# Moving finished batches of an attention stage to the next stage's token tiles inside the attention's loop

## The edit

As soon as a batch's sum is in `x[:, b, :]`, SyncE copies it on chip into the rows of `acc` that it belongs to (one or two pieces, as a batch can cross a tile's border). VectorE takes a tile's statistics at head 7, two batches after the batch that ends the tile. A tile's moves are counted on one of four semaphores, and a move into tile k waits until tile k - 4 has been measured. The gate and a small mask are loaded at the start of the attention. The store to and the load from `x3` are gone, and `tokens_block` begins with the aggregation.

```diff
+def token_pieces(b):
+    pieces, t = [], b * S
+    while t < (b + 1) * S:
+        k, p = t // P, t % P
+        n = min(P - p, (b + 1) * S - t)
+        pieces.append((slice(t - b * S, t - b * S + n), k, slice(p, p + n)))
+        t += n
+    return pieces
 ...
+        def tiles_ended(b):
+            return [k for k in range(TT) if (k * P + P - 1) // S == b]
+        def moves(k):
+            return sum(t % 4 == k % 4 and t <= k for b in range(NB) for _, t, _ in token_pieces(b))
 ...
             sp.dma_start(w_raw[:, :, :], wv_dram).then_inc(wv_loaded, 16)
+            sp.dma_start(gate[:, :, :], gate_dram).then_inc(loaded, 16)
+            sp.dma_start(lower[:, :], lower_dram.partition_broadcast(P)).then_inc(loaded, 16)
+
+            def move(b):
+                sp.wait_ge(x_ready, b + 1)
+                for rows, k, of_k in token_pieces(b):
+                    if k >= 4:
+                        sp.wait_ge(measured, k - 3)
+                    sp.dma_start(acc[of_k, k, :], x[rows, b, :]).then_inc(moved[k % 4], 16)
+
             for b in range(-1, NB):
                 if exists(b + 1):
                     swap_q(b + 1)
 ...
                 for c in range(NCH):
                     if exists(b + 1):
                         stack_k(b + 1, c)
+                if exists(b - 1):
+                    move(b - 1)
+            move(NB - 1)
 ...
-            pool.wait_ge(loaded, 48)
+            pool.wait_ge(loaded, 80)
 ...
+            def measure(k):
+                dve.wait_ge(moved[k % 4], 16 * moves(k))
+                nc.vector.bn_stats(acc_stats[:, k, :], acc[:, k, :]).then_inc(measured, 1)
 ...
                     if h >= 6 and exists(b + 1):
                         evacuate_v(b + 1, h - 6)
+                    if h == 7:
+                        for k in tiles_ended(b - 2):
+                            measure(k)
+            for k in tiles_ended(NB - 1):
+                measure(k)
 ...
-            pe.wait_ge(loaded, 48)
+            pe.wait_ge(loaded, 80)
 ...
 (tokens_block)
-        @block.sync
-        def _(sp):
-            sp.dma_start(x3_dram.rearrange("(b s) d -> s b d", s=S), x[:, :, :]).then_inc(x_loaded, 16)
-            sp.dma_start(gate[:, :, :], gate_dram).then_inc(loaded, 16)
-            sp.dma_start(lower[:, :], lower_dram.partition_broadcast(P)).then_inc(loaded, 16)
-            sp.wait_ge(x_loaded, 16)
-            sp.dma_start(acc[:, :, :], x3_dram.rearrange("(t p) d -> p t d", p=P)).then_inc(x_loaded, 16)
 ...
-            dve.wait_ge(x_loaded, 32)
-            for k in range(TT):
-                nc.vector.bn_stats(stats[:, k, :], acc[:, k, :]).then_inc(stats_done, 1)
-            dve.wait_ge(stats_done, TT)
-            variances(nc, dve, TT, stats, mv, sd, stats_done, TT, var_ready)
+            variances(nc, dve, TT, stats, mv, sd, stats_done, 0, var_ready)
```

More of the change, by code:

```diff
@@ L707, in _, with attention1_block @@
                         side_free = (x_ready, b)
-def attention1_block(nc, x, ident, stats, alpha, slot, ys_dram, ctx_dram, wq_dram, wk_dram, wv_dram, wo_dram, bo_dram):
+def token_pieces(b):
[6 more added lines that the diff above has]
+    return pieces
+def attention1_block(nc, x, ident, stats, alpha, slot, ys_dram, ctx_dram, wq_dram, wk_dram, wv_dram, wo_dram, bo_dram,
+                     acc, acc_stats, gate, gate_dram, lower, lower_dram):
     H, DK, NCH = 8, 64, 4
@@ L760, in attention1_block @@
         gathered = [m.sem(f"gathered{j}") for j in three]
+        moved = [m.sem(f"moved{j}") for j in range(4)]
+        measured = m.sem("measured")
         ctx_loaded = [m.sem(f"ctx_loaded{j}") for j in two]
@@ L1746, in _, with tokens_block @@
             peeled(nc.tensor, N_ST, tile)
-def tokens_block(nc, x, acc, x_s, comb, ident, x3_dram, gate_dram, lower_dram):
+def tokens_block(nc, acc, x_s, comb, ident, stats, gate, lower):
     R = 4
@@ L1754, in tokens_block @@
         m = Memory(nc, ctx, "tk")
-        gate = m.sb("gate", [P, DC, E1])
-        lower = m.sb("lower", [P, G1 * G1])
-        stats = m.sb("stats", [P, TT, 6])
         mv = m.sb("mv", [P, TT, 2])
@@ L1775, in tokens_block @@
         ps_l = [m.ps(f"ps_l{j}") for j in range(2)]
-        (loaded, x_loaded, stats_done, var_ready, sd_ready, xn_ready, t_done, high_ready,
+        (stats_done, var_ready, sd_ready, xn_ready, t_done, high_ready,
          low_ready, l_done, l_ready, score_ready, chain) = (
-            m.sem(n) for n in ("loaded", "x_loaded", "stats_done", "var_ready", "sd_ready",
+            m.sem(n) for n in ("stats_done", "var_ready", "sd_ready",
                                "xn_ready", "t_done", "high_ready", "low_ready", "l_done", "l_ready",
@@ L1799, in link @@
                 dve.wait_ge(chain, links[0])
-            dve.wait_ge(x_loaded, 32)
-            for k in range(TT):
-                nc.vector.bn_stats(stats[:, k, :], acc[:, k, :]).then_inc(stats_done, 1)
-            dve.wait_ge(stats_done, TT)
-            variances(nc, dve, TT, stats, mv, sd, stats_done, TT, var_ready)
+            variances(nc, dve, TT, stats, mv, sd, stats_done, 0, var_ready)
             dve.wait_ge(sd_ready, 1)
             nc.vector.reciprocal(rstd[:, :], sd[:, :]).then_inc(stats_done, 1)
-            dve.wait_ge(stats_done, TT + 2)
+            dve.wait_ge(stats_done, 2)
             for k in range(TT):
@@ L1822, in _ @@
             dve.wait_ge(score_ready, 1)
-            dve.wait_ge(loaded, 32)
             link(nc.vector.tensor_reduce(group[:, :, :], score[:, :, :].rearrange("p t (g e) -> p t g e", g=G1),
@@ L1883, in _ @@
         def _(pe):
-            pe.wait_ge(loaded, 32)
             def logits(k):
@@ L2073, in program @@
     ys_dram = nc.dram_tensor("sorted_out", [SLOTS, D], F32).ap()
-    x3_dram = nc.dram_tensor("x3", [T, D], F32).ap()
     q_dram = nc.dram_tensor("q_parts", [2, D, T], F32).ap()
@@ L2093, in program @@
             experts0_block(nc, weights, ident, xs_dram, ys_dram, a["affine"], a["b2"])
+        acc = m.sb("acc", [P, TT, D])
+        acc_stats = m.sb("acc_stats", [P, TT, 6])
+        gate = m.sb("gate", [P, DC, E1])
+        lower = m.sb("lower", [P, G1 * G1])
         attention1_block(nc, x, ident, stats, alpha, slot, ys_dram, a["ctx"], a["wq1"], a["wk1"], a["wv1"], a["wo1"],
-                         a["bo1"])
-        acc = m.sb("acc", [P, TT, D])
+                         a["bo1"], acc, acc_stats, gate, a["gate"], lower, a["lower"])
         x_s = [m.sb(f"x_s{i}", [P, DC, T], F32R) for i in range(2)]
         comb = m.sb("comb", [P, E1 + 1, TT])
-        tokens_block(nc, x, acc, x_s, comb, ident, x3_dram, a["gate"], a["lower"])
+        tokens_block(nc, acc, x_s, comb, ident, acc_stats, gate, lower)
         experts1_block(nc, acc, x_s, comb, a["we1"], a["out"].rearrange("b s d -> (b s) d"))
```

## The program it belongs to

```python
x = x + xattn0(layernorm(x), ctx)       # 16 heads
x = x + ffn0(layernorm(x))              # 8 experts, one for each token
x = x + xattn1(layernorm(x), ctx)       # 8 heads of 64, 361 keys in each batch
x = x + ffn1(layernorm(x))              # 32 experts, top 8 by group, and a shared one

def ffn1(flat):                         # flat: [3200, 256]
    scores = sigmoid(flat @ gate_w.T)
    topk_w, topk_i = group_topk(scores)             # 4 of 8 groups, then 8 of 32 experts
    ...
    return sum over experts of combine * (silu(flat @ wg.T) * (flat @ wu.T)) @ wd.T
```

## Where the time went without the edit

| what | before |
|---|---|
| time, median of 3 runs | 2715.89 us (2714.36 to 2718.18) |
| the profiled execution's own time | 2715.38 us |
| its span in the trace | 2713.6 us |
| busy share of PE / DVE / ACT / POOL | 87% / 62% / 43% / 51% |

### Its profile

One profiled execution on the slowest core, in us unless ns is written; L12 is line 12 of the kernel. 1 busy time (PEld: TensorE's weight loads), 2 busy tenths in 40 slices (PEclk: granted clock), 3 DMA queues, 4 the chain that ended last, 5 costly groups with the idle time before them and its releaser, 6 DMA issues. The chain is left out here.

```text
span 2713.6 us, 52486 instructions
## 1 busy us (share of the span) xinstructions
PE 2370.4 (87%) x18157; PEld 2106.7 (78%) x18157; DVE 1686.4 (62%) x3875; ACT 1163.0 (43%) x2307; POOL 1388.2 (51%) x1255
## 2 busy tenths in 40 slices
PE   4399999997178885999999999548999999999999
PEld 2278888886168885888888888447999999999998
DVE  6477777776456764667676676364555555555555
ACT  1155555554156662555555555222333333333332
POOL 2444444443547674777877777323334333333433
PEclk9699999997589997999999999858999999999999
DMA  3355555542245452323323222200000000000001
GB/s 108 103 117 116 121 115 119 114 103 90 90 169 195 173 202 88 86 71 72 73 71 77 70 70 61 86 24 30 12 17 17 12 17 12 17 17 12 17 12 49
DMA packets 142806, 205.11 MB, mean 76 GB/s; under 512 B 43237, under 2 KB 123949, under 8 KB 137005
## 3 DMA queue, kind: packets, MB, share of 16 engines
q1 hardware_dynamic: 123116, 167.00, 22.4%
q0 software_dynamic: 19520, 35.91, 4.8%
HBM read 109.76 MB, written 26.87 MB: 50 GB/s over the span
## 5 line engine op out<-in xcount | busy, mean ns | idle before, releaser
L1970 POOL TENSOR_TENSOR e_hid_s<-e_hid,e_hid_s 128x512 fp32r<-128x512 f32 (+1 forms) x231 | 271.5, 1175 | 537.8 <-ACT e_hid_s L2030 537.8
L1999 DVE TENSOR_TENSOR e_hid<-e_sg,e_ps_u 128x512 f32<-128x512 f32 (+1 forms) x231 | 145.6, 630 | 386.0 <-ACT e_sg L2023 320.6
L865 POOL TENSOR_SCALAR a_prob<-a_prob,a_row_inv 100x361 f32<-100x361 f32 x256 | 307.1, 1201 | 138.4 <-DVE a_row_inv L913 130.8
L61 PE MATMUL e_ps_g<-all_x_s,e_w_s 128*128 128x512 f32 (+1 forms) x1386 | 325.9, 370 | 31.0 <-POOL e_w_s L1962 31.0
L1983 DVE SCALAR_TENSOR_TENSOR all_acc<-e_ps_d,e_wt,all_acc 128x256 f32<-128x256 f32 x825 | 343.1, 476 | 1.2 <-PE e_ps_d L61 1.2
L61 PEld LDWEIGHTS e_ps_d<-e_w_s,e_hid_s 128*128 128x128 f32 x2475 | 325.3, 190 | 11.9 <-POOL e_hid_s L1970 1.8
L61 PE MATMUL e_ps_d<-e_w_s,e_hid_s 128*128 128x256 f32 x2475 | 332.7, 283 | 1.3 <-POOL e_hid_s L1970 1.3
L61 PE MATMUL e_ps_u<-all_x_s,e_w_s 128*128 128x512 f32 (+1 forms) x1386 | 321.2, 367 | 0.0
L436 DVE TENSOR_REDUCE a_neg_max<-a_ps_e 100x1 f32<-100x361 f32 x512 | 248.1, 526 | 70.8 <-PE a_ps_e L619 70.0
L61 PEld LDWEIGHTS e_ps_g<-all_x_s,e_w_s 128*128 128x128 f32 x1386 | 241.5, 190 | 54.5 <-POOL e_w_s L1962 31.1
L61 PEld LDWEIGHTS e_ps_u<-all_x_s,e_w_s 128*128 128x128 f32 x1386 | 254.0, 188 | 31.7
(11 more groups left out here) (220 smaller groups left out, 4508.7 us busy)
## 6 DMA issues: line engine op xcount, KB each, us to landing
w_w<-in_w SPq DMA_DIRECT2D x40, 1024.0 KB, 6.7
a_ks<-a_kl SPq DMA_DIRECT2D x256, 90.5 KB, 2.1
a_ks<-a_kt_s SPq DMA_DIRECT2D x256, 90.2 KB, 3.0
e_w<-in_we SPq DMA_DIRECT2D x33, 384.0 KB, 3.1
a_ctx<-in_ctx POOLq DMA_DIRECT2D x32, 361.0 KB, 3.5
a_ks<-a_kt_s POOLq DMA_DIRECT2D x128, 90.2 KB, 3.0
a_ctx<-in_ctx SPq DMA_DIRECT2D x32, 361.0 KB, 3.4
a_qs<-q_parts SPq DMA_DIRECT2D x96, 100.0 KB, 4.2
```

The costliest lines, as they stand in the source:

```text
L61: ins = nc.tensor.matmul(out, x, y, start=first and n == 0, stop=last and n == len(parts) - 1)
L865: nc.gpsimd.tensor_scalar(prob[n % 6][:, 0:NK], prob[n % 6][:, 0:NK], row_inv[:, b % 2, h:h + 1], None, ALU.mult).then_inc(n_ready, 1)
L1970: nc.gpsimd.tensor_tensor(hid_s[q][1][:, 0:cols], hid[q][:, 0:cols], hid_s[q][0][:, 0:cols].bitcast(F32), ALU.subtract).then_inc(hid_low, 1)
L1999: nc.vector.tensor_tensor(hid[q][:, 0:cols], sg[q][:, 0:cols], ps_u[q][:, 0:cols], ALU.mult).then_inc(hid_ready, 1)
```

## Measured

The kernel now needs 1.5% less time.

The changed kernel takes 2675.33 us (median, 2675.07 to 2677.40), the kernel before beside it 2717.03 us; the ratio is 0.9849, with a 95% interval of 0.9832 to 0.9866. That is 41.7 us less, and the time lies in the predicted range. The profiled executions' spans are 2673.0 us and 2713.6 us.

The account below looks back on a forecast made before the run. It took the bound to be a 43.2 us chain between the attention's last sum and the aggregation, with TensorE idle. 2715.9 - 39.7 + 1.2 = 2677.4 us; it predicted 2677 us, between 2667 and 2682.

Parts of the forecast that it names:

- the predicted range: Whole kernel: 2677 us predicted, between 2667 and 2682, with chance 0.97 for faster.
- The main cause: Between the attention's last sum and the aggregation: 3.5 us in place of 43.2 us, so 39.7 us less.
- What is left at the border: After the last sum: last move 2.5 us, one statistics instruction 0.33 us, waking and stage end about 0.6 us.
- The statistics in the loop: At each batch's end: 24 statistics fit VectorE's 1.26 us idle time at 0.4 us each, priced at nothing.
- The queue: SyncE's queue in the loop: moves delay a query swap by about 2 us, harmless since queries are wanted later.
- The strongest way to a slower kernel: Query swap late in the loop: 1.5 us in each of 32 batches, 48 us, time 2725 us; slower had chance 0.01.
- The allowance: 1 us for the attention loop and two loads at its start, 0.2 us for colder token-stage code.
- the sum, 38.5 us: Whole kernel: 39.7 us saved at the border less 1.2 us allowed, from 2715.9 to 2677.4 us.
- The clock of the token tiles: Token tiles: pause before them shrinks to some 6 us, clock still falls; if it holds, up to 10 us more go.
- The gate: Two loads moved to the attention's start: no gain claimed, only a share of the 1 us allowed there.

## Looking back

### Why the prediction was right

**The main cause.** Nearly all of the gain comes from the place, not from the route. The relayout of the whole result and its 25 statistics stood on a chain behind the attention's last sum, where TensorE had nothing to do. This border, from the end of the last sum to the start of the aggregation, took 43.17 us before (the store to HBM ran until 1757.6 us, the load back until 1769.35 us, then came 8.26 us of statistics) and 3.25 us after: 39.92 us of the 40.6 us by which the traced spans differ (2713.6 and 2673.0 us). With the old route through HBM kept, but inside the loop, the kernel took 2676.36 us against 2675.33 us for the changed one and 2717.03 us for the one before. With the on-chip moves kept, but behind the loop, it took 2706.78 us. The work is hidden there because TensorE sets the loop's pace: it was busy 99.27 of 100 us in the loop before and 99.26 after. The last batch cannot be hidden; everything ahead of it can.

**What is left at the border.** The prediction put 2.5 us for the last move with its issue, 0.33 us for one statistics instruction and 0.6 us around them, which stands on no measurement: 3.43 us, taken as 3.5 us. Measured: 2.50 us from the last sum to the last statistics instruction (1733.79 to 1736.29), then 0.43 us for it and 0.32 us of waiting at the end of the stage, 3.25 us. The move was sized by an on-chip copy of 90.5 KB that landed in 2.1 us, with its issue added. But the profile counts a landing from the start of the issue: with the moves going through HBM, the last load began at 1734.91 us, is listed with 1.9 us, and VectorE went on at 1736.85 us. So the issue was counted twice, and that 2.5 us was met all the same is luck: the move took longer than the copy. The Trainium skill, page "DMA: Bandwidth & Descriptors", section "Anatomy of one DMA", fits about 2.0 us plus bytes / 436 GB/s, for transfers issued by GpSimd; by that, 100 KB would be an estimate of 2.2 us. The trace, where SyncE issued the move, has some 0.3 us more: 1736.29 - 1733.8 = 2.5 us from the start of the issue to VectorE's next instruction.

**The statistics in the loop.** They were priced at nothing, because VectorE idled 1.26 us for TensorE at the place where they go. That held: the idle time became 0.91 us. With all statistics put behind the loop the kernel took 2684.59 us, the border was 7.83 us longer, and the loop took 601.6 us against 601.8 us with them.

**The queue.** The moves were said to delay the swap of the queries by about 2 us without harm. In a batch in the middle of the loop it is later by 3.15 us (3.25 instead of 0.10 us after the last stacked key), so that size was off, and no harm shows: the loop took 602.7 us before and 601.8 us after. The strongest way to a slower kernel, a swap that comes too late in each batch, did not occur.

**The allowance.** This is the step that missed. 1 us was set aside for the loop and the two loads at its start (the gate and the mask), and 0.2 us for a slower start of the token stage's code, neither worked out from a measurement. Behind the start of the aggregation the two kernels take 935.95 and 935.96 us, so the code cost nothing. The attention did take 1.14 us longer, but not for the reason given: the stretch up to its first sum is 2.0 us longer (75.5 against 73.5 us), and with the two loads taken out of it again it is still 75.4 us. Most of that is TensorE's clock, as the last section shows. That the allowance of 1 us is near the 1.14 us is luck. And the changed trace reached the attention 1.83 us earlier, in code that the change does not touch; so the sum, 38.5 us, stands beside 40.6 us by the spans and 41.7 us by the medians. The difference is within what runs of one kernel show: nine of the kernel before went from 2711.43 to 2721.60 us.

**The clock of the token tiles.** The pause of TensorE ahead of them was expected to shrink to 6 us and the clock to fall all the same. The pause is 6.79 us, where it was 46.79 us, and the 31 us of tiles ran at 0.50 of full speed before and after, which is 1.2 GHz. By windows (length, busy of PE, PEld, DVE, ACT and POOL, clock, DMA share, GB/s):

```profile
1734.00:1737.00 3.00, 0.00 (x0) 0.00 (x0) 0.55 (x2) 0.00 (x0) 0.00 (x0) 1.00 0.12 34
1737.00:1740.00 3.00, 0.00 (x0) 0.00 (x0) 2.60 (x29) 1.51 (x2) 0.00 (x0) 0.66 0.00 0
1740.00:1771.00 31.00, 29.76 (x150) 29.58 (x150) 11.41 (x27) 17.88 (x52) 18.34 (x25) 0.50 0.00 1
```

The Trainium skill, page "TensorE: Matmul & The Clock Gate", Part 1, has an idle TensorE go back to 1.2 GHz; the trace agrees, as the clock fell while TensorE stood idle. What the tiles would have taken at full clock was not tried.

**The gate.** The prediction gave its earlier load no gain of its own. With the two loads back in the token stage the kernel took 2678.99 us; in its trace the border stayed at 3.25 us and the first transposes came 0.28 us later.

### What to carry to other kernels

When a stage needs the whole result of the one before it in another layout, look at what stands between the last producer and the first consumer: whatever works on finished pieces belongs inside the producer's loop, and only the last piece's latency has to be left. The route matters little once it is hidden (4.53 us through HBM against 3.25 us on chip), and the on-chip route behind the loop was worth little (32.24 us), because its 56 small transfers were then paid by their issues. Ahead of such a move, look in the timeline for the idle time of the engine that takes the extra work, at the very place of the loop, and for who waits behind the new wait on the queue.

### What the runs showed of the hardware that was not expected

Issues of small on-chip transfers add up: 28 of them in a row, of at most 100 rows of 1 KB each, took 21.5 us on SyncE's queue and 21.9 us on ScalarE's at the same time, 0.77 to 0.78 us each. They are no slower for standing in a row: spread over the loop of the changed kernel, the 56 issues have a median of 0.78 us.

TensorE's clock can already fall in the drain of the attention's last batch, where TensorE waits for other engines between short groups. The last eight matmuls took 1.94 us before, in the changed kernel and with the statistics behind the loop. They took 3.71 us with all moves behind the loop, 3.56 us with the moves through HBM inside it and 3.33 us with the gate loaded in the token stage, where the drain has the same work for TensorE. By windows in the run with all moves behind the loop, at whose end those eight matmuls stand:

```profile
1726.00:1730.00 4.00, 2.95 (x32) 2.02 (x28) 3.14 (x10) 1.88 (x6) 3.71 (x4) 1.00 0.00 0
1730.00:1734.00 4.00, 2.82 (x30) 2.06 (x30) 0.94 (x2) 0.44 (x1) 1.71 (x2) 0.70 0.02 4
1734.00:1738.00 4.00, 3.71 (x8) 2.16 (x8) 0.06 (x1) 0.06 (x1) 0.00 (x0) 0.50 0.00 0
```

The same happens once ahead of the attention's first sum in the changed kernel: for 6 us, from 52 us after the attention's first load, the clock was 0.72, where the kernel before had 1.00. First before, then after:

```profile
1109.94:1115.94 6.00, 4.72 (x33) 3.87 (x34) 2.78 (x8) 2.65 (x7) 5.99 (x6) 1.00 0.34 82
1108.11:1114.11 6.00, 4.42 (x25) 3.31 (x24) 1.79 (x7) 2.18 (x6) 5.95 (x6) 0.72 0.35 84
```

In both kernels TensorE stands idle for 1.58 us at about the start of this window, waiting for GpSimd. The three groups of matmuls behind that pause (3, 12 and 6 of them) took 0.48, 0.74 and 1.67 us before and 0.76, 1.27 and 2.34 us after, 1.5 us more in all. All four variants of the changed kernel have the fall there too (0.77 with all moves behind the loop, 0.72 in the other three). So neither the moves, which begin only behind the first sum, nor the two early loads, which one of these runs does without, bring it about. Each such fall makes up 1 to 2 us of the differences in the attention's length, which was 676.5 to 679.9 us in the kernel before, the changed one and its four variants. Why they come in one kernel and not in another stays open, with one trace of each.
